# Reordering the patch embedding: 128-row chunks, four pixel buffers, and pixel arrays stored partition first

**Profile.** How to read it: one execution, slowest core, us unless ns; L and a number is a source line. 1 busy time by engine, 2 the same in 40 slices (tenths; PEclk the granted TensorE clock), 3 DMA queues, 4 the chain that set the end, 5 groups by cost and what they waited for, 6 DMA issues and landing times.

```text
span 1093.5 us, 29046 instructions
## 1 busy us (share of the span) xinstructions
PE 875.4 (80%) x10136; PEld 782.5 (72%) x10137; DVE 719.3 (66%) x2288; ACT 471.1 (43%) x916; POOL 498.2 (46%) x820
## 2 busy tenths in 40 slices
PE   0678398787869999478898888888883499999994
PEld 0667387677768888467787777877773399999993
DVE  5456666766776666357788887888877265655652
ACT  0114144434443333145555555555553155555552
POOL 4942234333343333724564655546556034344443
PEclk9879655555555555555555555555555599999997
DMA  8546201121110000000010000001002323333332
GB/s 207 147 138 172 83 1 45 43 87 43 43 51 0 0 0 1 1 2 2 11 32 9 13 10 27 14 9 31 11 11 76 95 38 53 52 53 54 51 55 26
DMA packets 29358, 49.13 MB, mean 45 GB/s; under 512 B 5495, under 2 KB 22426, under 8 KB 29282
## 3 DMA queue, kind: packets, MB, share of 16 engines
q1 hardware_dynamic: 16344, 35.05, 11.3%
q0 software_dynamic: 11136, 9.55, 6.3%
q10 hardware_dynamic: 1834, 3.95, 1.4%
HBM read 33.81 MB, written 13.50 MB: 43 GB/s over the span
## 4 chain that ended last, share of the span: by engine, by line
PE 37%; issue 23%; POOL 19%; DVE 10%; DMA 6%; ACT 2%; SPq 1%; POOLq 1%; DVEq 0%; ACTq 0%
PE ps_s L1421 10%; POOL p_lo L594 9%; PE ps_q L1302 6%; PE ps_q L1436 4%; PE ps_o L1436 3%; DMA pixT<-in_pixT 3%; POOL routed L653 3%; PE ps_q L1231 2%; DVE mpad L1067 2%; PE ps_o L1310 2%; PE ps_v L1317 2%; PE ps_a L1346 1%; POOL rstd_s L628 1%; POOL stream L637 1%; DMA w_center<-in_w_center 1%
## 5 line engine op out<-in xcount | busy, mean ns | idle before, releaser
L594 POOL TENSOR_TENSOR p_lo<-probs,p_hi 81x243 f16<-81x243 f32 x256 | 164.7, 674 | 187.3 <-ACT probs L754 186.2
L1302 PE MATMUL ps_q<-aT,w_qk 96*128 96x81 f16 x2304 | 169.4, 271 | 40.5 <-DVE aT L1010 26.3
L1302 PEld LDWEIGHTS ps_q<-aT,w_qk 96*128 96x128 f16 x2304 | 158.2, 145 | 53.1 <-DVE aT L1010 30.4
L1421 PE MATMUL ps_s<-xs,w 97*128 97x256 f16 (+1 forms) x1008 | 120.4, 279 | 6.8 <-DVE xs L1186 4.8
L1361 PE MATMUL ps_q<-values,p_hi 81*81 81x33 f16 x768 | 110.7, 224 | 8.0 <-POOL p_lo L594 4.2
L1421 PEld LDWEIGHTS ps_s<-xs,w 97*128 (+1 forms) x1008 | 99.5, 100 | 23.4 <-issue 8.8
L1361 PEld LDWEIGHTS ps_q<-values,p_hi 81*81 81x81 f16 x768 | 106.0, 174 | 12.9 <-issue 5.5
L1363 PE MATMUL ps_q<-values,p_lo 81*81 81x17 f16 x768 | 108.6, 212 | 0.0
L1363 PEld LDWEIGHTS ps_q<-values,p_lo 81*81 81x81 f16 x768 | 103.6, 175 | 0.0
L1190 DVE TENSOR_TENSOR hs<-h,hs 128x512 f16<-128x512 f32 x84 | 55.4, 685 | 64.2 <-ACT hs L816 64.2
L668 POOL DMA_INDIRECT out<-ys,picked x56 | 87.0, 1553 | 17.7 <-issue 17.1
(11 more groups left out here) (223 smaller groups left out, 2009.8 us busy)
## 6 DMA issues: line engine op xcount, KB each, us to landing
w_whole<-in_e SPq DMA_DIRECT2D x16, 576.0 KB
pix<-in_pix SPq DMA_DIRECT2D x16, 367.5 KB
pixT<-in_pixT SPq DMA_DIRECT2D x16, 367.5 KB, 4.6
picked<-routed SPq DMA_DIRECT2D x28, 194.0 KB, 2.4
w_center<-in_w_center SPq DMA_DIRECT2D x5, 576.0 KB, 11.9
out<-stream SPq DMA_DIRECT2D x4, 486.0 KB
routed<-padding SPq DMA_DIRECT2D x9, 194.0 KB, 5.3
w_qk<-in_qk ACTq DMA_DIRECT2D x2, 576.0 KB
```

What stands on the lines that cost most here:

```text
L594: last = tt(p_lo[:, p, r], probs[:, r], p_hi[:, p, r], ALU.subtract)
L1302: last = pe.matmul(ps_q[:, (a * GROUPS + g) * SEQ:(a * GROUPS + g + 1) * SEQ], w_qk16[:, block, w, c, a, g, :], aT[:, p, x, c, :], start=( ...
L1421: last = pe.matmul(bank[:, m * WIDE:(m + 1) * WIDE], w1[0:k, bass.ds(first + at, 128)], xs[0:k, p, x, c, :], start=(i == 0), stop=(i == le ...
```

**Old kernel.**

- median of 3 executions: 1095.91 us (1091.46 to 1099.83)
- the profiled execution: 1095.36 us, span 1093.5 us
- PE busy over the span: 875.4 us (80%)
- DVE / ACT / POOL busy: 719.3 / 471.1 / 498.2 us
- HBM read, written: 33.81 MB, 13.50 MB

**Reference program.**

```python
x5 = concatenate([x] + _shifts(x), axis=-1)         # x: (32, 112, 112, 3), five copies -> 15 channels
tokens = _patchify(x5, 16)                          # (32, 49, 3840)
ln = (tokens - mu) * rsqrt(var + 1e-3) * gamma + beta
h = einsum('bnf,fd->bnd', ln, W) + b                # W: (3840, 192)
h = concatenate([h, txt], axis=1)                   # (32, 81, 192)
h = h + attn(layernorm(h))                          # 12 heads
h = h + ffn(layernorm(h))                           # attention again, then 8 experts, top 2 of 8
```

**Modification.** The embedding is reordered throughout.

- w_fold, w_center and w_halo have chunks of 128 rows: six own chunks and two halo chunks (the last half zero) where there were ten of 96. pixT grows to 128 partitions of 784 numbers (392 KB a pair instead of 367.5).
- pix and pixT have four buffers instead of two, and the product rotates over four PSUM banks. pixT is loaded ahead of pix. pix goes as one transfer of 96 rows and one of 2.
- In HBM both arrays are stored with the partition first and the pair second. A row of a transfer stays contiguous, 3840 B for pix and 3136 B for pixT, and lies 16 such rows from the next.
- The fold starts with ScalarE (shift 0), GpSimd (shift 3) and VectorE (the rest), and TensorE begins on each chunk as it is folded.
- The bias from beta and the column sums are computed by TensorE matmuls instead of GpSimd adds.
- The variance is finished in three batches (8, 6 and 2 pairs); bn_aggr writes straight to mv, without the copy.
- Small loads move to ScalarE's queue, the attention weights to SyncE's queue behind the pixels of pair 8, the text and routing constants behind the pixels and the first expert. The low parts of block 1's weights are made by GpSimd in steps 1 to 3 of block 0, and block 0 waits for its own low parts alone.

```diff
-CENTER_CHUNKS = CENTER // KC
-FEATURE_CHUNKS = FEATURES // KC
+KE = 128
+CENTER_CHUNKS = CENTER // KE
+HALO_CHUNKS = -(-HALO // KE)
+FEATURE_CHUNKS = CENTER_CHUNKS + HALO_CHUNKS
+DEEP = 4
...
-BEHIND = PAIRS - 3 * BLOCKS
-MOVE_BEHIND = BEHIND + 2
+BATCHES = ((0, 8), (8, 14), (14, 16))
+MOVES = ((0, 4), (4, 8), (8, 12), (12, 14))
+LATE = (14, 16)
 EARLY = IMAGES - 4
-ATTN_LOADS = 16 * (3 * BLOCKS + 1)
+ATTN_LOADS = 16 * (4 * BLOCKS + 1)
 EPS = 1e-5
 CONSTS = 6
...
+            raw = tmp("raw", [PAIR, PAIRS, DIM])
+            pix = tmp("pix", [PAIR, DEEP, FEATURES])
+            pixT = tmp("pixT", [KE, DEEP, FEATURE_CHUNKS, PAIR])
+            w_fold = tmp("w_fold", [KE, FEATURE_CHUNKS, DIM])
+            w_halo = tmp("w_halo", [KE, HALO_CHUNKS, DIM])
+            w_center = tmp("w_center", [KE, SHIFTS, CENTER_CHUNKS, DIM])
+            w_scaled = tmp("w_scaled", [KE, 2, CENTER_CHUNKS, DIM])
 
...
-        def move(eng, k, second, moved, count=1):
-
-            eng.wait_ge(emb_done, k + count)
-            eng.dma_start(by_tile[:, bass.ds(k, count), second, :],
-                          raw[second * PATCHES:(second + 1) * PATCHES, bass.ds(k, count), :]).then_inc(moved, 16)
+        def move(eng, first, last, second, moved):
+
+            eng.wait_ge(emb_done, last)
+            eng.dma_start(by_tile[:, first:last, second, :],
+                          raw[second * PATCHES:(second + 1) * PATCHES, first:last, :]).then_inc(moved, 16)
+
+        def shift_chunk(s, c):
+            return s * CENTER_CHUNKS + c
+
+        def embedded(k):
+            return (ps_q, ps_a, ps_o, ps_s[:, 0])[k % DEEP][0:PAIR, 0:DIM]
 
         @block.sync
         def _(sp):
-            sp.dma_start(gain[:, :], t["gain"]).then_inc(small_in, 16)
-            sp.dma_start(shift[:, :], t["shift"]).then_inc(small_in, 16)
-            sp.dma_start(b_row[:, :], t["tok_b"]).then_inc(small_in, 16)
-            sp.dma_start(w_halo[:, :, :], t["w_halo"]).then_inc(halo_in, 16)
             for s in ARRIVAL:
                 sp.dma_start(w_center[:, s], t["w_center"][:, s]).then_inc(shift_in[s], 16)
 
-            def load(k, p, known):
-                if known is None or known >= 2:
-
-                    sp.wait_ge(pix_used, k - 1)
-                    sp.wait_ge(emb_ps, k - 1)
-                sp.dma_start(pix[:, p, :], t["pix"][k]).then_inc(pix_in[p], 16)
-                sp.dma_start(pixT[:, p, :, :], t["pixT"][k]).then_inc(pixT_in[p], 16)
-
-            for name, tile in (("affine", affine), ("gate", w_gate), ("before", before), ("iota", iota),
-                               ("region", region), ("dest", dest), ("padding", padding), ("jota", jota)):
-                sp.dma_start(tile[:], t[name]).then_inc(route_in, 16)
-            for k in range(2):
-                load(k, k, k)
-
...
-            with sp.Fori((PAIRS - MOVE_BEHIND) // 2, PAIRS // 2) as pair:
-                move(sp, pair * 2, 0, moved_late[0], 2)
+            for k in range(PAIRS):
+                p = k % DEEP
+                if k >= DEEP:
+                    sp.wait_ge(emb_ps, k - DEEP + 1)
+                sp.dma_start(pixT[:, p, :, :], t["pixT"][:, k]).then_inc(pixT_in[p], 16)
+                if k >= DEEP:
+                    sp.wait_ge(pix_used, k - DEEP + 1)
+                sp.dma_start(pix[0:KC, p, :], t["pix"][0:KC, k]).then_inc(pix_in[p], 16)
+                sp.dma_start(pix[KC:PAIR, p, :], t["pix"][KC:PAIR, k]).then_inc(pix_in[p], 16)
+                if k == 8:
+                    for b in range(BLOCKS):
+                        sp.dma_start(w_qk[:, b], t["qk"][b]).then_inc(attn_in, 16)
+                        sp.dma_start(w_v[:, b], t["v"][b]).then_inc(attn_in, 16)
+                        sp.dma_start(w_p[0:KC, b], t["p"][b, 0:KC]).then_inc(attn_in, 16)
+                        sp.dma_start(w_p[KC:KC + 1, b], t["p"][b, KC:KC + 1]).then_inc(attn_in, 16)
+            sp.dma_start(stream[PATCHES:SEQ, :, :], t["txt"]).then_inc(text_in, 16)
+            for first, last in MOVES:
+                move(sp, first, last, 0, emb_moved[0])
+            move(sp, *LATE, 0, moved_late[0])
 
             for p in range(2):
-                sp.wait_ge(emb_moved[p], 16 * (PAIRS - MOVE_BEHIND))
-                sp.wait_ge(moved_late[p], 16 * MOVE_BEHIND // 2)
+                sp.wait_ge(emb_moved[p], 16 * len(MOVES))
+                sp.wait_ge(moved_late[p], 16)
             sp.wait_ge(w_lo_ready, 3 * BLOCKS)
...
             load_expert(0)
+            for name, tile in (("affine", affine), ("gate", w_gate), ("before", before), ("iota", iota),
+                               ("region", region), ("dest", dest), ("padding", padding), ("jota", jota)):
+                sp.dma_start(tile[:], t[name]).then_inc(route_in, 16)
...
-            for s in (3, 4):
-                pool.wait_ge(shift_in[s], 16)
-                nc.gpsimd.tensor_tensor(w_scaled[:, s], w_center[:, s],
-                                        gain[:, s * CENTER_CHUNKS:(s + 1) * CENTER_CHUNKS].unsqueeze(2)
-                                        .to_broadcast([KC, CENTER_CHUNKS, DIM]), ALU.mult).then_inc(scaled_pool, 1)
-            pool.wait_ge(scaled_pool, 2)
-            nc.gpsimd.tensor_tensor(w_scaled[:, 3], w_scaled[:, 3], w_scaled[:, 4], ALU.add).then_inc(scaled_pool, 1)
-
+            pool.wait_ge(shift_in[3], 16)
+            nc.gpsimd.tensor_tensor(w_scaled[:, 1], w_center[:, 3],
+                                    gain[:, shift_chunk(3, 0):shift_chunk(4, 0)].unsqueeze(2)
+                                    .to_broadcast([KE, CENTER_CHUNKS, DIM]), ALU.mult).then_inc(scaled_pool, 1)
             pool.wait_ge(halo_in, 16)
             n = SHIFTS * CENTER_CHUNKS
             nc.gpsimd.tensor_tensor(w_fold[:, CENTER_CHUNKS:, :], w_halo[:, :, :],
-                                    gain[:, n:n + 2].unsqueeze(2).to_broadcast([KC, 2, DIM]), ALU.mult)\
-                .then_inc(scaled_pool, 1)
-
-            pool.wait_ge(folded, 1)
-            nc.gpsimd.tensor_tensor(w_halo[:, :, :], w_halo[:, :, :],
-                                    shift[:, n:n + 2].unsqueeze(2).to_broadcast([KC, 2, DIM]), ALU.mult)\
-                .then_inc(offset_step, 1)
-            for s in range(SHIFTS):
-                nc.gpsimd.tensor_tensor(w_center[:, s], w_center[:, s],
-                                        shift[:, s * CENTER_CHUNKS:(s + 1) * CENTER_CHUNKS].unsqueeze(2)
-                                        .to_broadcast([KC, CENTER_CHUNKS, DIM]), ALU.mult).then_inc(offset_step, 1)
...
             def reciprocal_root(part):
 
-                at = slice(part * PAIRS // 2, (part + 1) * PAIRS // 2)
+                at = slice(*BATCHES[part])
                 pool.wait_ge(var_ready, part + 1)
                 nc.gpsimd.tensor_tensor(stat[:, 7, at], stat[:, 6, at], half[0:PAIR, at], ALU.pow).then_inc(rstd_ready, 1)
 
             reciprocal_root(0)
 
-            for b in range(BLOCKS):
-                for i, (whole, parts) in enumerate(((w_qk, w_qk16), (w_v, w_v16), (w_p, w_p16))):
-                    pool.wait_ge(w_hi_ready, 3 * b + i + 1)
-                    nc.gpsimd.tensor_tensor(parts[:, b, 1], whole[:, b], parts[:, b, 0], ALU.subtract)\
-                        .then_inc(w_lo_ready, 1)
+            def weight_low(b, i):
+
+                whole, parts = ((w_qk, w_qk16), (w_v, w_v16), (w_p, w_p16))[i]
+                pool.wait_ge(w_hi_ready, 3 * b + i + 1)
+                nc.gpsimd.tensor_tensor(parts[:, b, 1], whole[:, b], parts[:, b, 0], ALU.subtract)\
+                    .then_inc(w_lo_ready, 1)
+
             reciprocal_root(1)
+            for i in range(3):
+                weight_low(0, i)
+            reciprocal_root(2)
...
+                if known is not None and 1 <= known <= 3:
+                    weight_low(1, known - 1)
...
-            act.dma_start(stream[PATCHES:SEQ, :, :], t["txt"]).then_inc(text_in, 16)
+            act.dma_start(gain[:, :], t["gain"]).then_inc(small_in, 16)
+            act.dma_start(shift[:, :], t["shift"]).then_inc(small_in, 16)
+            act.dma_start(b_row[:, :], t["tok_b"]).then_inc(small_in, 16)
+            act.dma_start(w_halo[:, :, :], t["w_halo"]).then_inc(halo_in, 16)
             act.dma_start(slot_rows[:, :], t["slot_rows"]).then_inc(attn_in, 16)
-            act.wait_ge(folded, 1)
-            for b in range(BLOCKS):
-                act.dma_start(w_qk[:, b], t["qk"][b]).then_inc(attn_in, 16)
-                act.dma_start(w_v[:, b], t["v"][b]).then_inc(attn_in, 16)
-                act.dma_start(w_p[:, b], t["p"][b]).then_inc(attn_in, 16)
-
-            def stage(k, p):
+            act.wait_ge(small_in, 48)
+            act.wait_ge(shift_in[0], 16)
+            for c in range(CENTER_CHUNKS):
+                at = shift_chunk(0, c)
+                nc.scalar.activation(w_scaled[:, 0, c], w_center[:, 0, c], ACT.Copy, scale=gain[:, at:at + 1])\
+                    .then_inc(scaled_act, 1)
+
+            def stage(k):
 
```

(221 more changed lines are left out.)

38 lines of the change are left out of this document (7 added, 31 removed).

**Estimate beforehand.** The turn of two pixel buffers, not an engine, was taken to bound the embedding. Last pix 25 us earlier plus 3 us off the tail, less 4 us in block 0, gave 24 to 26 us off: 1070 us, range 1056 to 1088 us.

**After the run.** The kernel now needs 2.9% less time.

The changed kernel takes 1063.24 us (median of 4 runs, 1059.81 to 1066.53) where the kernel before takes 1095.38 us (4 runs, 1091.46 to 1099.83). The ratio is 0.9705, with a 95% interval of 0.9657 to 0.9754: 32 us less. The profiled execution took 1063.34 us.

The account below looks back on a forecast made before the run.

Parts of the forecast that it names:

- The bound before: Embedding: the turn of two pixel buffers, not an engine, binds; transfers of pixT alternate with the products that free buffers.
- the sum: Whole kernel: last pix 25 us earlier, 3 us off the tail, less 4 us in block 0; 24 to 26 us off.
- Transfers at 215 GB/s, last pix at 84 us: Embedding loads: 17.4 MB at 215 GB/s take 81 us from 3 us, so the last pix lands 25 us earlier.
- TensorE keeps up: Embedding products: 16 matmuls take 2.8 to 4.2 us against 3.5 us or so of transfer a pair.
- The tail, 3 us off: Last pix to attention, 15.4 us before: fewer finishes (seven) and the store follow the variance's root, 3 us off.
- 4 us lost in block 0: Attention block 0: GpSimd makes block 1's low parts, nearly 5 us on an engine on the chain; 4 us lost.
- The placement in HBM: Pixel loads: rows 50 to 61 KB apart might halve the rate, 160 us, end near 1145 us; slower-by-over-1% chance 0.05.

**Why the prediction was right, and where its steps failed.**

**The cause.** The time fell by 32 us because the first attention block starts 30.3 us earlier (94.1 us instead of 124.4 us), and that start moved in two halves. About 15.6 us are everything but the pixel feed, the earlier fold above all: with two pixel buffers and the old order of pixel loads, but the new fold, products and statistics, attention started at 108.8 us. 11.9 us of them were there when the first product started (17.2 us instead of 29.1); what gives the other 3.7 us was not separated. The other 14.7 us are the feed of pixels: 7.2 us for loading pixT first and pix in two parts, still with two buffers (101.6 us), and 7.5 us for four buffers (94.1 us; against a like kernel at 91.6 us it is 10.0). These pieces are each read from one trace of a kernel, and kernels with nearly the same loads differ by up to 3 us in them. The median times split alike: 0.985 of the kernel before with the old buffers and order of loads, 0.979 with two buffers and the new order, 0.971 with the whole change. The prediction gave the whole gain to the feed; the direction and size held, the reason only by half.

**The bound before.** The prediction said that the turn of two buffers bound the embedding, not an engine. After the first product this holds: with two buffers and the old loads put back, loads of pixT and products alternated on the chain again, 4.1 us and 4.5 us for one turn. The number of buffers alone is half of it, as the 7.2 us for the order and the waits show. One row was misread on the way: the product that ends at 104.8 us in the kernel before is not the last but that of the third pair from the end, and the last starts at 110.3 us; the sum did not use it. The turn does not hold for the first 29 us, which the sum left out as a stage of its own. There TensorE waited for the fold, which ended on VectorE, and 11.9 us went from it. With chunks of 96 rows the first product started at 22.1 us, so 4.9 us of them belong to the 128 rows (fewer chunks, and 302 GB/s instead of 196 in the first 10 us); the other 7.0 us come with the new division of the fold and the queues. The largest piece that the traces show of these is VectorE's own: sixteen multiply-adds of 96x192 took 11.8 us in the kernel before and 5.9 us with the new division at the same shape. These sixteen also began 3.3 us earlier (12.0 us instead of 15.3), and the steps behind them took 2.1 us more.

**Why VectorE was slow.** An instruction of VectorE with two tensor inputs stood still while GpSimd ran a tensor_tensor: one that takes 0.37 us took 2.95 us beside a subtraction of 3.08 us, and moving such subtractions beside six others stretched them from 2.06 us to 6.19 us, and attention started 4.6 us later than in a like kernel. The first case on the timeline of the changed kernel (start us, us):

```profile
74.28 3.08 POOL L544 TENSOR_TENSOR w_qk<-w_qk 96x1536 f16<-96x1536 f32 x1
...
74.63 2.95 DVE L906 SCALAR_TENSOR_TENSOR raw<-colsum,stat,raw 98x192 f32<-98x192 f32 x1
```

bn_stats, with one input, did not suffer: 1.01 us for two, both beside a GpSimd that scaled weights in the kernel before and beside an idle one after. A copy of six numbers for each pair, which the change dropped, has one input too, and yet was stretched: of fifteen in the kernel before five took 0.44 to 1.91 us, each beside an add or a subtraction on GpSimd, and the other ten 0.17 or 0.18 us. With them 8.5 us of VectorE's busy time are gone; how much of that the start of attention gained was not separated. The Trainium skill, page "SBUF — State Buffer", section "Who interferes with whom", says that the two engines contend only at a shared pair of ports, which one of them locks for its whole instruction, and that a VectorE instruction with two SBUF inputs needs it against a GpSimd instruction that reads SBUF. For instructions with two inputs and for bn_stats the traces agree: 2.95 us beside 3.08 us of subtraction, and 1.01 us for two bn_stats either way.

**Transfers at 215 GB/s, last pix at 84 us.** The prediction took this rate from a window of the kernel before, in which weights in chunks of 96 rows were loaded, and it was too low. The changed kernel moved 302 and 310 GB/s in its first 20 us and 234 to 241 GB/s from 40 to 70 us. They were not free of gaps: SyncE issued no load from 8.5 to 20.0 us, while all four buffers waited for the first products, and the window from 20 to 30 us moved 175 GB/s. The last product started at 73.3 us, so its pixT had landed by then, and the last pair's statistics began at 78.5 us without waiting for pix: all pixels were there at least 5.5 us earlier than forecast.

**TensorE keeps up.** Right, though the forecast of 2.8 to 4.2 us a product was missed at both ends: 16 matmuls took 2.6 us without a wait before them and 5.2 us after a long one. The granted clock was 1.00, the level of 2.4 GHz, in the windows from 0 to 40 us, in which TensorE was busy without a break from 6.7 us on, first with matmuls for the bias, then with products; it was 0.68 from 50 to 60 us, after a wait of 5 us behind the attention weights (the product of pair 8 started at 43.9 us, the next at 51.6). In the kernel before it was 0.66 to 0.88 in the windows from 40 to 90 us, and in most turns there one of two products took 5.2 to 5.3 us after a wait for pixT, where the other took 3.3 us. So part of what the new feed gives is that products no longer start after a wait; how much was not separated.

**The tail, 3 us off.** Wrong as a sum. The prediction took 3 us off the 15.4 us from the last pix to attention. From the start of the last pair's statistics to attention it took 15.6 us (78.5 to 94.1), as much as the 15.4 us before (109.0 to 124.4). The last statistics and the last finish on the timeline (start us, us), first of the kernel before, then of the changed kernel:

```profile
108.99 1.02 DVE L874 BATCH_NORM_STATS2 bn_c<-pix 98x6 f32<-98x384 f32 x2 [1.24 <-DMA pix<-in_pix]
...
123.72 0.74 DVE L919 SCALAR_TENSOR_TENSOR raw<-raw,stat,bias_all 98x192 f32 x2
```

```profile
78.49 1.01 DVE L864 BATCH_NORM_STATS2 bn_c<-pix 98x6 f32<-98x384 f32 x2
...
89.05 0.74 DVE L910 SCALAR_TENSOR_TENSOR raw<-raw,stat,bias_all 98x192 f32<-98x192 f32 x2
```

VectorE's own part did shrink by 4.1 us, to 11.3 us. Fewer finishes are a small piece of it: those of ten pairs follow the last statistics, where the prediction counted seven and the kernel before has eleven. What took the gain back is a wait of 4.3 us that the change added: attention waits for a store that contains pairs 12 and 13, 5.1 us long, where the kernel before had stored the rows it needed long ago and attention began right behind the last finish. With the rows of pairs 8 to 13 taken out of the wait attention started at 87.3 us, again right behind the last finish. The prediction named the store and priced it at nothing. Besides, VectorE was now behind the products: the last statistics did not wait for pix.

**4 us lost in block 0.** The mechanism was right and the size near at its place: a gap of 3.0 us stands on the chain at 110.2 us. But it did not reach the end. From the first maximum reduction to the end of the span the kernel before takes 960.9 us, and the seven kernels with the change, whole or in part, take 957.3 to 963.5 us, 960.2 us on average; from the first to the last reduction it is 681.3 us before and 680.3 to 682.6 us in the seven. With the work moved out of block 0, ahead of it, it cost 4.1 us there and the kernel took 1065.55 us. By what the 3 us are made up for within the attention blocks stays open, and so do the last 2 us between 30.3 us at the start of attention and 32 us at the end, which are within this scatter.

**The placement in HBM.** The feared case was that rows 50 to 61 KB apart halve the rate, with an end near 1145 us (its own terms, 79 us more of transfers on top of 1070 us, give about 1149). Nothing of it showed: with the pair first again the kernel took 1062.95 us, ratio 0.9716 (0.9676 to 0.9756) against 0.9705. The Trainium skill, page "DMA: Bandwidth & Descriptors", section "Latency and other measured facts", reports copies that get slower where the row pitch grows from 512 KiB (207 GB/s) to 2 MiB and more (164 and less). The pitches here are 61,440 and 50,176 B, far below that, so no run here tests these figures; at the pitches here no loss showed.

So the forecast of 25 us off came near 32 us through misses that partly cancel: the transfers were faster and the fold shorter than reckoned, the tail was longer, and the loss in block 0 did not last. That the size came out so near is in part luck.

**What to carry to other kernels.**

Before a gain is put down to deeper buffers, split the stage at its first product: what comes earlier before the loop starts is another cause, and here it was worth about as much. When an engine is freed to run ahead, look at who sets the end of the stage next (here VectorE and a store that attention did not need). Before work is moved into idle time of GpSimd, look at what VectorE runs beside it: here instructions with two tensor inputs, and some copies, waited for GpSimd's tensor_tensor to end.

**What was not expected of the hardware.**

- Two-input instructions of VectorE stand still beside GpSimd's tensor_tensor: 6.19 us instead of 2.06 us for six, while a bn_stats kept its 0.5 us. The prediction had no price for the two engines working side by side.
- Loading the same weights in 128 rows rather than 96 raised the first 10 us from 196 to 302 GB/s; for pixels, 96 or 128 rows made no such difference (265 and 268 GB/s with 96 rows of pixT; 238 and 234, and with the pair first in HBM 265 and 265, with 128; from 50 to 70 us).
